# Prefix states of a linear attention summed in PSUM, and the positive part of its rows computed by ScalarE

## The chip, the cores and the metric

One core of a Trainium2 chip runs one program: four layers on x of 4 x 1024 tokens by 128 features. The metric is device time in microseconds (us) of one execution. TensorE (PE) multiplies matrices into the eight banks of PSUM, VectorE (DVE) and ScalarE (ACT) read PSUM and SBUF, GpSimd (POOL) works on SBUF, SyncE (SP) issues the DMAs. The engines run their own instruction lists and meet at semaphores.

## The reference, cut to what matters

The change lies in the last layer, in the stage that projects its normalised input. The linear attention of that layer is computed chunk by chunk, with a state S and its normaliser z carried along the tokens (here C is 128 tokens, H is 16 heads, E is 8):

```python
q = jax.nn.elu(q * np.float32(E ** (-0.5))) + np.float32(1.0001)
k = jax.nn.elu(k) + np.float32(1.0001)
...
def step(carry, inp):
    S, z = carry
    qi, ki, vi = inp
    A = jnp.einsum('bhce,bhde->bhcd', qi, ki) * tril
    num = jnp.einsum('bhce,bhef->bhcf', qi, S) + jnp.einsum('bhcd,bhdf->bhcf', A, vi)
    den = jnp.einsum('bhce,bhe->bhc', qi, z) + A.sum(-1)
    o = num / (den[..., None] + 1e-06)
    S = S + jnp.einsum('bhce,bhcf->bhef', ki, vi)
    z = z + ki.sum(2)
    return ((S, z), o)
```

elu(x) + 1.0001 is exp(min(x, 0)) + max(x, 0) + 1e-4, and so the kernel computes it: a negative part (`low`), its exponential, and a positive part.

## The kernel before

The stage is the function `l3_project`. The tokens go through it in eight chunks of 512 (`NC` = 8, k = 0 to 7), each of four tiles of 128 (`CH` = 4, t = 0 to 3). A sequence of 1024 tokens is two chunks, u = 0 and u = 1, so the state starts from zero at even k and carries over at odd k. Each engine has a list of stages with a lag, and `lagged` writes them out: in turn i an engine does the stage with lag l for chunk i - l. What a chunk costs in the steady part is therefore one turn of the slowest engine, or of the slowest ring of engines that wait for one another.

- DVE, per turn: `add_states` (lag 3), `norm` (lag 0), `features` (lag 2). `features` takes the keys and values of the chunk from banks 4 and 5 (`kv32`, L2712), makes `klow`, the value copies and `kf` (L2717 to L2724), then the linear query and key rows (i = 2, 3) from banks 1 and 2: `low` (L2736), the positive part into `f32` (L2738), the sum with the exponential (L2742), the addition of 1e-4 (L2744), the bf16 part and the rest (L2747, L2748). Then the windowed values (L2752) and the clipped projection (L2760). `add_states` masks the four tile products by head (`outer`, L2777) and adds them one after another to `states` (L2783).
- PE, per turn: `tile_products` (lag 3, one product of `kf` and `vaug` for each tile, L2891), `turn` (lag 1, two transposed copies of the input, L2845, L2850), `linear` (lag 2, the rows i = 2, 3, L2856, and then keys and values, L2866), `state_sums` (lag 3, L2903, L2904), `others` (lag 2: the clipped projection, L2874, L2875, the rows i = 0, 1, again L2856, and the windowed values, L2883).
- ACT, per turn: `keep` (lag 1), `keep_state_sums` (lag 3, L2828, L2829), `rows` (lag 2: exponential of `klow`, L2808, of the two `low`, L2811, then the windowed rows, L2819, L2820).
- POOL splits each row into three bf16 parts (L2667 to L2671) once DVE or ACT has handed it over, and SP stores them. The next stage starts behind a barrier of all engines.

The waits that tie the turn together: PE's rows i = 0, 1 wait until DVE has taken the rows i = 2, 3 out of banks 1 and 2 (`taken_l`); PE's keys and values wait until DVE has taken the tile products out of banks 4 and 5 (`outer_taken`); PE's `state_sums` wait for `states_ready`; DVE's `k_features` addition (L2724) waits for ACT's exponential of `klow`.

Of the kernel before, what the change touches and what calls it, by code (L numbers as in the profile page):

```python
# [9 lines left out]
ACT = mybir.ActivationFunctionType  # L10
# [3 lines left out]
P = 128  # L14
# [4 lines left out]
CH = 4  # L19
# [2537 lines left out]
def l3_project(pr):  # L2557
# [6 lines left out]
    with ExitStack() as ctx:  # L2564
# [21 lines left out]
        kv32 = pr.sb(ctx, "kv32", [P, CH, 2 * D])  # L2586
# [3 lines left out]
        states = pr.sb(ctx, "states", [P, CH + 1, SC])  # L2590
        outer = pr.sb(ctx, "outer", [P, CH, SC])
# [12 lines left out]
        rows_w, rows_l = S("windowed_rows_ready", 2), S("linear_rows_ready")  # L2604
        taken_l = S("linear_rows_taken", 2)
        low_ready, low_exp = S("low_ready"), S("low_exp")
        va_sum, va_taken = S("va_sum", 2), S("va_taken", 1)
        kv_sum, kv_taken = S("kv_sum"), S("kv_taken", 1)
# [3 lines left out]
        outer_sum, outer_taken = S("outer_sum"), S("outer_taken", 1)  # L2612
        states_ready = S("states_ready")
# [6 lines left out]
        with nc.Block() as block:  # L2620
# [59 lines left out]
            def _(v):  # L2680
# [10 lines left out]
                for e in (va_taken, kv_taken, y_taken, outer_taken):  # L2691
                    v.sem_inc(e.sem, 1)
                v.sem_inc(taken_l.sem, 2)
# [12 lines left out]
                def features(k, u, j):  # L2706
                    c = Chain(v, dv)
                    c.base = k * 18

                    v.wait_ge(kv_sum.sem, kv_sum.at(k))  # L2710
                    for half in range(2):
                        c.step(v.tensor_tensor(kv32[:, 2 * half:2 * half + 2],  # L2712
                                               pr.ps[:, 4 + half].rearrange("p (t c) -> p t c", t=2),
                                               bkv[:].unsqueeze(1).broadcast_to([P, 2, 2 * D]), ALU.add))
                    c.wait()
                    v.sem_inc(kv_taken.sem, 1)
                    v.tensor_scalar(klow[:], kv32[:, :, 0:D], 0.0, None, ALU.min).then_inc(klow_ready.sem, 1)  # L2717
                    c.step(v.tensor_copy(vaug[:, :, 0:D], kv32[:, :, D:]))
                    c.step(v.tensor_copy(pr.vs[:, ds(j * H, H), u * CH:(u + 1) * CH, 0:E],
                                         kv32[:, :, D:].rearrange("p t (h e) -> p h t e", e=E)))  # L2720
                    c.step(v.tensor_scalar(kf[:], kv32[:, :, 0:D], 0.0, 1e-4, ALU.max, ALU.add))
# [5 lines left out]

                    v.wait_ge(out_sum.sem, out_sum.at(k - 1))
                    for i in (2, 3):  # L2730
                        n = k * 4 + i - 2
                        ps = pr.ps[:, 1 + i % 2]

                        v.wait_ge(split.sem, split.at(n - 4))
                        v.wait_ge(row_sum.sem, row_sum.at(n))
                        v.tensor_scalar(low[:, i - 2], ps, bqk[:, i:i + 1], 0.0, ALU.add, ALU.min)\  # L2736
                            .then_inc(low_ready.sem, 1)
                        c.link(v.tensor_scalar(f32[:, i], ps, bqk[:, i:i + 1], 0.0, ALU.add, ALU.max))  # L2738
                        v.sem_inc(taken_l.sem, 1)
                    for i in (2, 3):  # L2740
                        v.wait_ge(low_exp.sem, low_exp.at(k * 2 + i - 2))
                        c.link(v.scalar_tensor_tensor(out=f32[:, i], in0=f32[:, i], scalar=SCALE if i == 2 else 1.0,  # L2742
                                                      in1=low[:, i - 2], op0=ALU.mult, op1=ALU.add))
# [3 lines left out]
                        c.link(v.tensor_copy(parts[:, u, i, 0], f32[:, i]))  # L2747
                        c.link(v.tensor_tensor(rest[:, i - 1], f32[:, i], parts[:, u, i, 0], ALU.subtract))  # L2748
                        v.sem_inc(rows_l.sem, 1)
# [13 lines left out]
                    assert c.n == 18  # L2763

                def add_states(k, u, j):
                    c = Chain(v, state_steps)
                    c.base = k * 7

                    v.wait_ge(out_sum.sem, out_sum.at(k - 1))
                    if u == 0:  # L2770
                        c.step(v.memset(states[:, 0], 0.0))
                    else:
                        c.step(v.tensor_copy(states[:, 0], states[:, CH]))

                    v.wait_ge(outer_sum.sem, outer_sum.at(k))
                    for half in range(2):
                        c.step(v.tensor_tensor(outer[:, 2 * half:2 * half + 2],  # L2777
# [3 lines left out]
                    v.sem_inc(outer_taken.sem, 1)  # L2781
# [3 lines left out]
                    assert c.n == 7  # L2785

                lagged(v, (3, add_states), (0, norm), (2, features))

            @block.scalar
            def _(act):  # L2790
# [3 lines left out]
                act.sem_inc(rows_w.sem, 2)  # L2794
                act.wait_ge(loaded, 16 * NW)

# [9 lines left out]
                def rows(k, u, j):  # L2806
                    act.wait_ge(klow_ready.sem, klow_ready.at(k))
# [26 lines left out]
            def _(pe):  # L2834
                pe.wait_ge(loaded, 16 * NW)
                pe.wait_ge(ready, 7)
# [22 lines left out]
                def linear(k, u, j):  # L2859
# [4 lines left out]
                    pe.wait_ge(outer_taken.sem, outer_taken.at(k - 1))  # L2864
# [5 lines left out]
                def others(k, u, j):  # L2870
# [6 lines left out]
                    rows(k, u, 2, taken_l, k * 2)  # L2877
                    rows(k, u, 3, taken_l, k * 2 + 1)
# [8 lines left out]
                def tile_products(k, u, j):  # L2887
# [833 lines left out]
```

## Time and profile before

| | us |
|---|---|
| median of 3 runs (2900.74 to 2905.03) | 2902.41 |
| the profiled execution | 2902.32 |
| its span, first to last instruction | 2900.6 |
| the stage, first DVE instruction on a chunk to the first instruction of the next stage | 2136.70 to 2345.64 |
| DVE busy, mean of seven turns of 23.78 us | 20.65 |
| PE busy, same turns | 17.30 |
| POOL busy, same turns | 11.93 |
| ACT busy, same turns | 6.40 |

### The profile page before, as it was taken

The numbers are of one execution on the slowest core, as the hardware profiler recorded it, in microseconds if no ns is written. First come the engines' busy times: TensorE is split into PE (matmuls) and PEld (weight loads), VectorE is DVE, ScalarE is ACT, GpSimd is POOL, SyncE is SP. The second block draws the span as 40 slices with busy tenths as digits, with TensorE's granted clock in tenths as the row PEclk, the third lists the DMA queues.
The fourth block names the chain that finished last, engine by engine and source line by source line (L and its number), as shares of the span: only waits on it lengthen the run. The fifth ranks groups of instructions, "written<-read, shape, count | busy, mean of one in ns | idle before, by whom it ended". The sixth has DMA issues, their size and how long they took to land. (4 is left out here: it accounts for less than half of the span.)

```text
span 2900.6 us, 54348 instructions
## 1 busy us (share of the span) xinstructions
PE 2367.8 (82%) x15865; PEld 1376.3 (47%) x15865; DVE 1805.6 (62%) x4465; ACT 998.8 (34%) x1741; POOL 1320.7 (46%) x1823
## 2 busy tenths in 40 slices
PE   3585999998999982769778889999956769999666
PEld 1253434434344331546556664444434447777435
DVE  5896766667667665445666662333358868888551
ACT  2221444444444440224322222222222225555322
POOL 3546788888888861000011113434425434444331
PEclk9796999999999995889889999999978869999879
DMA  1250111111111107000013004354212224444330
GB/s 64 66 124 27 43 43 46 39 46 45 40 46 42 42 34 196 12 15 1 1 71 55 1 1 97 67 109 73 36 30 71 68 95 150 152 149 150 122 105 29
DMA packets 117295, 188.81 MB, mean 65 GB/s; under 512 B 13571, under 2 KB 41275, under 8 KB 116695
## 3 DMA queue, kind: packets, MB, share of 16 engines
q1 hardware_dynamic: 110590, 177.00, 21.2%
q10 hardware_dynamic: 6624, 10.82, 1.3%
q8 instruction: 41, 0.67, 0.1%
q14 instruction: 40, 0.32, 0.0%
HBM read 131.04 MB, written 56.74 MB: 65 GB/s over the span
## 5 line engine op out<-in xcount | busy, mean ns | idle before, releaser
L797 POOL TENSOR_SCALAR one_hot<-places,slot 128x256 bf16<-128x256 f32 x512 | 461.9, 927 | 13.4 <-POOL slot L794 13.4
L885 DVE CUSTOM_DVE_ANT_0 masked_scores<-banks,band_mask 128x384 bf16<-128x384 f32 (+1 forms) x512 | 253.7, 523 | 194.6 <-PE banks L992 149.9
L1733 DVE SCALAR_TENSOR_TENSOR hidden<-banks,m_b,gelu 128x512 f32<-128x512 f32 x120 | 90.0, 750 | 218.3 <-ACT gelu L1774 218.3
L1774 ACT ACTIVATE gelu<-banks,m_b 128x512 f32<-128x512 f32 x136 | 93.5, 687 | 265.3 <-PE banks L1790 265.3
L3097 ACT ACTIVATE p_windowed<-banks 128x512 f32<-128x512 f32 (+1 forms) x256 | 145.9, 571 | 101.4 <-PE banks L3167 84.4
L1049 PE MATMUL banks<-p_local,v_banded 128*32 128x384 f32 (+2 forms) x1280 | 176.6, 406 | 0.0
L3021 POOL TENSOR_SCALAR_AFFINE_SELECT p_windowed<-p_windowed 128x512 f32<-128x512 f32 x128 | 81.5, 637 | 207.0 <-ACT p_windowed L3097 207.0
L992 PE MATMUL banks<-k_stack,q_stack 72*128 72x384 bf16 (+1 forms) x512 | 143.9, 322 | 26.1 <-DVE q_stack L903 26.0
L890 DVE TENSOR_REDUCE maxima<-banks 128x2 f32<-128x512 f32 x256 | 158.7, 681 | 0.3 <-PE banks L999 0.2
L940 ACT ACTIVATE p_local<-banks 128x768 f32<-128x768 f32 x128 | 96.9, 808 | 164.6 <-PE banks L1032 164.6
L1719 POOL TENSOR_TENSOR hidden_gated<-hidden,m_gates_by_unit 128x512 f32<-128x512 f32 x60 | 76.0, 1267 | 155.3 <-DVE hidden L1733 150.1
L1789 PE MATMUL banks<-xn_turned,m_w 128*128 128x512 f32 x272 | 141.6, 602 | 2.8 <-PEq L84 2.8
L1790 PE MATMUL banks<-xn_turned,m_w 128*128 128x512 f32 x272 | 140.2, 597 | 0.0
L1800 PE MATMUL banks<-hidden_gated,m_w 128*128 128x512 f32 x272 | 138.8, 593 | 1.2 <-POOL hidden_gated L1719 1.2
L3141 PE MATMUL banks<-k_stack,q_stack 72*128 72x256 bf16 (+1 forms) x512 | 124.3, 273 | 14.7 <-DMA k_linear<-k_parts 14.7
L1032 PE MATMUL banks<-q_stack,k_stack 102*128 102x384 bf16 (+1 forms) x512 | 120.5, 317 | 12.7 <-ACT p_top L923 12.0
L3143 PE MATMUL banks<-mask_by_query,ident_b 128*128 128x256 bf16 (+1 forms) x512 | 127.5, 273 | 0.0
L3190 PE MATMUL banks<-p_windowed,v_windowed 128*32 128x256 f32 (+1 forms) x1152 | 124.9, 349 | 2.7 <-POOL p_windowed L3024 2.3
L923 ACT ACTIVATE p_top<-banks 128x1024 f32<-128x1024 f32 x128 | 124.3, 1021 | 1.7 <-PE banks L1026 1.7
L1049 PE MATMUL banks<-p_top,v_selected 128*32 128x512 f32 x512 | 123.3, 603 | 1.4 <-POOL p_local L824 1.4
L1719 POOL TENSOR_TENSOR hidden_gated<-hidden,gates_by_unit 128x512 f32<-128x512 f32 x60 | 76.0, 1266 | 105.9 <-DVE hidden L1733 99.4
L3050 DVE TENSOR_REDUCE maxima<-banks 128x2 f32<-128x512 f32 x192 | 120.5, 678 | 2.6 <-PE banks L3143 2.4
(448 smaller groups left out, 5670.1 us busy)
## 6 DMA issues: line engine op xcount, KB each, us to landing
head_sums<-sums SPq DMA_DIRECT2D x128, 256.0 KB, 2.0
q_stack<-q_parts SPq DMA_DIRECT2D x128, 144.0 KB
k_stack<-k_parts SPq DMA_DIRECT2D x128, 144.0 KB
m_gates_by_unit<-turned_gates SPq DMA_DIRECT2D x4, 3840.0 KB, 25.1
gates_by_unit<-turned_gates SPq DMA_DIRECT2D x4, 3840.0 KB, 25.3
value_sums<-head_sums SPq DMA_DIRECT2D x40, 256.0 KB, 4.8
inverses<-inverse_denominators ACTq DMA_DIRECT2D x40, 256.0 KB, 5.2
q_linear<-q_parts SPq DMA_DIRECT2D x64, 144.0 KB
```

Of the source, the lines that this page charges most:

```text
L797: ins = pool.tensor_scalar(hot[u][:, t], places[:], slot8[:, t:t + 1], None, ALU.is_equal)
L885: v.tensor_tensor_reduce(out=seen[:, t, lo:hi], in0=query_ps(G_LOC[t])[:, lo:hi], in1=mask[:, lo:hi], scale=1.0, scalar=LOW, op0=ALU.add, ...
L890: v.reduce_max(mx[:, 1, t:t + 2], ps.rearrange("p (t k) -> p t k", t=2), AX).then_inc(reduced.sem, 1)
L992: mm = pe.matmul(ps[:, lo:hi], qst[u][0:KQ, t * P:(t + 1) * P], kst[u][0:KQ, (t - 1) * P + lo:(t - 1) * P + hi], start=True, stop=True)
L1049: mm = pe.matmul(out[:, lo * P:hi * P], w, x, start=start, stop=not start, skip_group_check=True)
L1719: pool.tensor_tensor(hidg[:, n % HID], hid[:, n % HID], gb[k % 2][:, n % NE - NS], ALU.mult)\
L1789: pe.matmul(h_ps(n), w1[:, n % NE, 0:P], x, start=True, stop=True)
L1790: pe.matmul(g_ps(n), w1[:, n % NE, P:2 * P], x, start=True, stop=True).then_inc(h_sum, 1)
L1800: pe.matmul(y_ps(k), w2[:, n % NE], hidg[:, n % HID], start=n % NE == 0, stop=False)\
L3097: nc.scalar.activation(p_win[u % 2][:, 2 * g:2 * g + 2].rearrange("p t q -> p (t q)")[:, 0:w], key_ps(u, NT2 + g)[:, 0:w], ACT.Exp, scale= ...
L3143: mm = pe.matmul(s, pr.idb[:], mask_q[:, lo:], start=False, stop=True)
L3190: mm = pe.matmul(value_ps[q, (lo - h * CH) * P:(hi - h * CH) * P], v_win[u][:, t], p_win[u][:, t, (lo - t) * P:(hi - t) * P], start=i < 2, ...
```

## The change

Three things are rearranged in `l3_project`, and nothing outside it.

1. The prefix sums over tiles move from DVE to PE. `prefix_products` gives tile t not one product but the sum of the products of tiles 0 to t, accumulated in its PSUM region, and for odd chunks an identity times the last state of the chunk before ahead of them: 10 fp32 products for an even chunk and 14 for an odd one, where there were 4. DVE then only masks the four sums by head, straight into `states` (`mask_states`); the four additions, the copy or memset of `states[:, 0]` and the buffer `outer` go. `state_sums` reads the state of tile t - 1, or a buffer of zeros.
2. The positive part of the linear rows moves from DVE to ACT: two Relu activations from PSUM, with the query's scale and scaled bias in them, at the head of ACT's `rows`. DVE makes `low` after them. The 1e-4 goes into the addition, so that L2744 has no successor. PE's rows i = 0, 1 now wait for `low_ready`.
3. Keys and values leave PSUM by separate additions, two for the keys (`k32`) and two for the values, straight into `vaug`; the copy L2718 goes. The keys and values of the next chunk wait for `states_ready` where they waited for `outer_taken`.

```diff
                     v.wait_ge(kv_sum.sem, kv_sum.at(k))
-                    for half in range(2):
-                        c.step(v.tensor_tensor(kv32[:, 2 * half:2 * half + 2],
...
+                    def biased(dst, cols):
+                        for half in range(2):
+                            c.step(v.tensor_tensor(dst[:, 2 * half:2 * half + 2, 0:D],
+                                                   pr.ps[:, 4 + half].rearrange("p (t c) -> p t c", t=2)[:, :, cols],
+                                                   bkv[:, cols].unsqueeze(1).broadcast_to([P, 2, D]), ALU.add))
+                        c.wait()
+
+                    biased(k32, slice(0, D))
+                    v.tensor_scalar(klow[:], k32[:], 0.0, None, ALU.min).then_inc(klow_ready.sem, 1)
+                    biased(vaug, slice(D, 2 * D))
...
-                        v.tensor_scalar(low[:, i - 2], ps, bqk[:, i:i + 1], 0.0, ALU.add, ALU.min)\
+                        v.wait_ge(relu_done.sem, relu_done.at(k * 2 + i - 2))
+                        v.tensor_scalar(low[:, i - 2], pr.ps[:, 1 + i % 2], bqk[:, i:i + 1], 0.0, ALU.add, ALU.min)\
                             .then_inc(low_ready.sem, 1)
-                        c.link(v.tensor_scalar(f32[:, i], ps, bqk[:, i:i + 1], 0.0, ALU.add, ALU.max))
-                        v.sem_inc(taken_l.sem, 1)
...
-                        c.link(v.tensor_scalar(f32[:, i], f32[:, i], 1e-4, None, ALU.add))
...
-                def add_states(k, u, j):
+                def mask_states(k, u, j):
...
+                    v.wait_ge(prefix_sum.sem, prefix_sum.at(k))
                     for half in range(2):
-                        c.step(v.tensor_tensor(outer[:, 2 * half:2 * half + 2],
+                        c.step(v.tensor_tensor(states[:, u, 2 * half:2 * half + 2],
...
-                    for t in range(CH):
-                        c.link(v.tensor_tensor(states[:, t + 1], states[:, t], outer[:, t], ALU.add))
                     v.sem_inc(states_ready.sem, 1)
...
                 def rows(k, u, j):
+                    act.wait_ge(out_sum.sem, out_sum.at(k - 1))
+                    act.wait_ge(rows_l.sem, rows_l.at(k * 2 - 1))
+                    for i in (2, 3):
+                        act.wait_ge(row_sum.sem, row_sum.at(k * 4 + i - 2))
+                        nc.scalar.activation(f32[:, i], pr.ps[:, 1 + i % 2], ACT.Relu,
+                                             scale=SCALE if i == 2 else 1.0, bias=bqs[:] if i == 2 else bqk[:, 3:4])\
+                            .then_inc(relu_done.sem, 1)
                     act.wait_ge(klow_ready.sem, klow_ready.at(k))
...
-                    rows(k, u, 2, taken_l, k * 2)
-                    rows(k, u, 3, taken_l, k * 2 + 1)
+                    rows(k, u, 2, low_ready, k * 2)
+                    rows(k, u, 3, low_ready, k * 2 + 1)
...
                     for t in range(CH):
-                        mm = pe.matmul(pr.ps[:, 4 + t // 2, (t % 2) * SC:(t % 2 + 1) * SC], kf[:, t], vaug[:, t],
-                                       start=True, stop=True)
-                    mm.then_inc(outer_sum.sem, 1)
+                        if u:
+                            pe.matmul(to(t), pr.idf[:], states[:, 0, CH - 1], start=t % 2 == 0, stop=False,
+                                      skip_group_check=True)
+                        for s in range(t + 1):
+                            mm = pe.matmul(to(t), kf[:, s], vaug[:, s], start=not u and t % 2 == 0 and s == 0,
+                                           stop=s == t, skip_group_check=True)
+                    mm.then_inc(prefix_sum.sem, 1)
```

On DVE, `features` of one chunk before the change (names: kv is `kv32`, rows is `f32`, banks is PSUM):

```order
L2712 TENSOR_TENSOR kv_429<-banks,bkv 128x512 x2
L2717 TENSOR_SCALAR klow<-kv_429 128x512
L2718 COPY v_aug<-kv_429 128x4x128
L2719 COPY linear_values<-kv_429 128x16x4x8
L2721 TENSOR_SCALAR k_features<-kv_429 128x512
L2724 TENSOR_TENSOR k_features<-k_features,klow 128x512
L2736 TENSOR_SCALAR low<-banks,bqk 128x512
L2738 TENSOR_SCALAR rows_426<-banks,bqk 128x512
L2736 TENSOR_SCALAR low<-banks,bqk 128x512
L2738 TENSOR_SCALAR rows_426<-banks,bqk 128x512
L2742 SCALAR_TENSOR_TENSOR rows_426<-rows_426,low 128x512
L2744 TENSOR_SCALAR rows_426<-rows_426 128x512
```

The same place on DVE with the change (k is `k32`; line numbers are those of the changed kernel):

```order
L2716 TENSOR_TENSOR k_429<-banks,bkv 128x256 x2
L2722 TENSOR_SCALAR klow<-k_429 128x512
L2716 TENSOR_TENSOR v_aug<-banks,bkv 128x2x128 x2
L2724 COPY linear_values<-v_aug 128x16x4x8
L2726 TENSOR_SCALAR k_features<-k_429 128x512
L2729 TENSOR_TENSOR k_features<-k_features,klow 128x512
L2734 TENSOR_SCALAR low<-banks,bqk 128x512 x2
L2738 SCALAR_TENSOR_TENSOR rows_426<-rows_426,low 128x512
L2742 CAST parts<-rows_426 128x512
L2744 TENSOR_TENSOR rest<-rows_426,parts 128x512
```

The two instructions on positive parts have left the list between the two `low`, and the addition behind each sum has gone; four narrower additions stand where two wide ones and a copy stood.

On ACT, the end of one turn before the change, from the copies of the state sums on:

```order
L2828 ACTIVATE state_sums<-banks 128x512
L2829 ACTIVATE state_denominators<-banks 16x512
L2808 ACTIVATE klow<-klow 128x512
L2811 ACTIVATE low<-low 128x512 x2
L2819 ACTIVATE rows_426<-banks,bqk 128x512
```

And with the change:

```order
L2824 ACTIVATE state_sums<-banks 128x512
L2825 ACTIVATE state_denominators<-banks 16x512
L2800 ACTIVATE rows_426<-banks,bq_scaled 128x512
L2800 ACTIVATE rows_426<-banks,bqk 128x512
L2804 ACTIVATE klow<-klow 128x512
L2807 ACTIVATE low<-low 128x512 x2
```

The two Relu stand behind the copies of the state sums and ahead of the exponential of `klow`.

On PE, the products of an odd chunk and what follows them, with the change; before, the first eight rows were the one row `L2891 MATMUL banks<-v_aug,k_features 128x144 x4`:

```order
L2892 MATMUL banks<-states,ident_f 128x144
L2895 MATMUL banks<-v_aug,k_features 128x144
L2892 MATMUL banks<-states,ident_f 128x144
L2895 MATMUL banks<-v_aug,k_features 128x144 x2
L2892 MATMUL banks<-states,ident_f 128x144
L2895 MATMUL banks<-v_aug,k_features 128x144 x3
L2892 MATMUL banks<-states,ident_f 128x144
L2895 MATMUL banks<-v_aug,k_features 128x144 x4
L2841 MATMUL banks<-ident_f,xnc 128x128 x4
L2846 MATMUL banks<-ident_f,x2c 128x128 x4
```

All 14 stand ahead of the transposes of `turn` and of everything that PE does later in the turn.

## Rows read from the trace of the kernel before

**Rows 1.** Seven turns of the stage, 2165.71 to 2332.14: busy us (instructions) by engine.

```profile
sum 166.43, PE 121.12 PEld 73.47 DVE 144.58 ACT 44.83 POOL 83.50; mean PE 17.30 PEld 10.50 DVE 20.65 ACT 6.40 POOL 11.93
```

**Rows 2.** Groups of DVE instructions in the stage: count, busy us, mean ns.

```profile
L2783 DVE TENSOR_TENSOR states<-states,outer 128x144 f32<-128x144 f32 x32 | 24.6, 767 | 2.0 <-DVE outer L2777 0.9
...
L2738 DVE TENSOR_SCALAR rows<-banks,bqk 128x512 f32<-128x512 f32 x16 | 11.9, 742 | 0.0
...
L2712 DVE TENSOR_TENSOR kv<-banks,bkv 128x512 f32<-128x512 f32 x16 | 10.2, 680 | 7.5 <-PE banks L2866 7.4
L2744 DVE TENSOR_SCALAR rows<-rows 128x512 f32<-128x512 f32 x16 | 10.2, 640 | 0.5
...
L2777 DVE TENSOR_TENSOR outer<-banks,own_head 128x288 f32<-128x288 f32 x16 | 6.3, 432 | 0.0
```

**Rows 3.** Timeline, DVE: first hand-over of linear rows, chunk 0 and chunk 7.

```profile
2159.30 0.69 DVE L2748 TENSOR_TENSOR rest<-rows,parts 128x512 f32<-128x512 f32 x1
...
2325.61 0.69 DVE L2748 TENSOR_TENSOR rest<-rows,parts 128x512 f32<-128x512 f32 x1
```

**Rows 4.** Timeline, PE: one turn, start us, us, idle before it.

```profile
2183.30 1.05 PE L2883 MATMUL banks<-wva,chunk 128*128 128x128 f32 x8
2184.19 1.15 PE L2891 MATMUL banks<-v_aug,k_features 128*128 128x144 f32 x8
2185.17 0.60 PE L2845 MATMUL banks<-ident_f,xnc 128*128 128x128 f32 x4
...
2186.95 1.88 PE L2856 MATMUL banks<-chunk,wqk 128*128 128x512 f32 x4
2190.62 1.99 PE L2866 MATMUL banks<-wkv,chunk 128*128 128x256 f32 x8 [1.78 <-DVEq L2781]
2194.06 0.46 PE L2903 MATMUL banks<-rows,states 128*128 128x128 f32 x2 [1.45 <-DVEq L2784]
...
2196.99 0.49 PE L2874 MATMUL banks<-wb,chunk 128*128 128x128 f32 x2
...
2203.46 3.77 PE L2856 MATMUL banks<-chunk,wqk 128*128 128x512 f32 x4 [3.07 <-DVEq L2739]
2207.03 1.09 PE L2883 MATMUL banks<-wva,chunk 128*128 128x128 f32 x8
```

**Rows 5.** Timeline, ACT, same turn.

```profile
2197.28 0.60 ACT L2828 ACTIVATE state_sums<-banks 128x512 f32 x1 [9.34 <-PE banks L2904]
2197.77 0.57 ACT L2829 ACTIVATE state_denominators<-banks 16x512 f32<-16x512 f32 x1
2199.90 0.63 ACT L2808 ACTIVATE klow<-klow 128x512 f32<-128x512 f32 x1 [1.56 <-DVE klow L2717]
...
2205.64 0.69 ACT L2819 ACTIVATE rows<-banks,bqk 128x512 f32<-128x512 f32 x1 [0.58 <-PE banks L2856]
```

**Rows 6.** Timeline, DVE, same turn.

```profile
2200.91 0.69 DVE L2724 TENSOR_TENSOR k_features<-k_features,klow 128x512 f32<-128x512 f32 x1
2201.94 0.75 DVE L2736 TENSOR_SCALAR low<-banks,bqk 128x512 f32<-128x512 f32 x1 [0.34 <-DVE k_features L2724]
2202.61 0.74 DVE L2738 TENSOR_SCALAR rows<-banks,bqk 128x512 f32<-128x512 f32 x1
```

**Rows 7.** Two stretches of that turn: busy us (instructions), then granted clock, DMA.

```profile
2196.99:2200.20 3.21, 3.21 (x17) 2.36 (x16) 3.05 (x6) 1.36 (x3) 2.22 (x3) 1.00 0.35 93
2200.40:2203.46 3.06, 0.00 (x0) 0.00 (x1) 2.58 (x5) 0.77 (x2) 0.00 (x0) 0.50 0.09 25
```

**Rows 8.** Timeline, PE, in a later stage: fp32 products accumulated four to a region.

```profile
2885.02 7.31 PE L3526 MATMUL banks<-w,hidden 128*128 128x128 f32 x64
```

**Rows 9.** Timeline, DMA issues on SP, end of the stage.

```profile
2339.37 1.86 SPq L154 DMA_DIRECT2D k_parts<-parts  x3
2342.93 0.33 SPq L2641 DMA_DIRECT2D state_denominators<-state_denominators  x1
2345.64 0.38 SPq L2975 DMA_DIRECT2D mask_by_query<-in_mask_win_q  x1
```

More of the change, by code:

```diff
@@ L2589, in l3_project @@
         vaug = pr.sb(ctx, "v_aug", [P, CH, SC])
-        states = pr.sb(ctx, "states", [P, CH + 1, SC])
-        outer = pr.sb(ctx, "outer", [P, CH, SC])
+        no_state = pr.sb(ctx, "no_state", [P, SC])
+        states = pr.sb(ctx, "states", [P, 2, CH, SC])
+        bqs = pr.sb(ctx, "bq_scaled", [P, 1])
         st_den = pr.sb(ctx, "state_denominators", [H, 2, CW])
@@ L2603, in l3_project @@
         row_sum, split = S("row_sum"), S("split", 4)
[L2604 to L2605 removed]
+        rows_w, rows_l = S("windowed_rows_ready", 2), S("linear_rows_ready", 2)
+        relu_done = S("linear_rows_relu", 2)
         low_ready, low_exp = S("low_ready"), S("low_exp")
         va_sum, va_taken = S("va_sum", 2), S("va_taken", 1)
[L2608 removed]
+        kv_sum = S("kv_sum")
         klow_ready, klow_exp = S("klow_ready"), S("klow_exp")
@@ L2690, in _ @@
                 c.link(v.tensor_tensor(wb[:], wb[:], wbs[:], ALU.mult))
-                for e in (va_taken, kv_taken, y_taken, outer_taken):
+                c.link(v.memset(no_state[:], 0.0))
+                c.link(v.tensor_scalar(bqs[:], bqk[:, 2:3], SCALE, None, ALU.mult))
+                for e in (va_taken, y_taken, states_ready):
                     v.sem_inc(e.sem, 1)
-                v.sem_inc(taken_l.sem, 2)
+                v.sem_inc(rows_l.sem, 2)
                 def norm(k, u, j):
@@ L2707, in features @@
                     c = Chain(v, dv)
-                    c.base = k * 18
+                    c.base = k * 15
                     v.wait_ge(kv_sum.sem, kv_sum.at(k))
-                    for half in range(2):
-                        c.step(v.tensor_tensor(kv32[:, 2 * half:2 * half + 2],
[L2713 to L2718, printed above, removed]
+                    def biased(dst, cols):
[7 more added lines that the diff above has]
+                    biased(vaug, slice(D, 2 * D))
                     c.step(v.tensor_copy(pr.vs[:, ds(j * H, H), u * CH:(u + 1) * CH, 0:E],
-                                         kv32[:, :, D:].rearrange("p t (h e) -> p h t e", e=E)))
-                    c.step(v.tensor_scalar(kf[:], kv32[:, :, 0:D], 0.0, 1e-4, ALU.max, ALU.add))
+                                         vaug[:, :, 0:D].rearrange("p t (h e) -> p h t e", e=E)))
+                    c.step(v.tensor_scalar(kf[:], k32[:], 0.0, 1e-4, ALU.max, ALU.add))
                     c.wait()
@@ L2794, in _ @@
                 act.sem_inc(rows_w.sem, 2)
+                act.sem_inc(relu_done.sem, 2)
                 act.wait_ge(loaded, 16 * NW)
+                act.wait_ge(ready, 9)
                 def keep(k, u, j):
@@ L2835, in _ @@
                 pe.wait_ge(loaded, 16 * NW)
-                pe.wait_ge(ready, 7)
+                pe.wait_ge(ready, 9)
                 for e in (turned1, turned2, va_sum, y_sum):
@@ L2902, in state_sums @@
                         tile = slice(t * P, (t + 1) * P)
-                        pe.matmul(pr.ps[:, 7, tile], states[:, t, 0:D], f32[:, 2, tile], start=True, stop=True)
-                        mm = pe.matmul(pr.ps[0:H, 3, tile], states[:, t, D:SC], f32[:, 2, tile], start=True, stop=True)
+                        state = states[:, u, t - 1] if t else states[:, 0, CH - 1] if u else no_state[:]
+                        pe.matmul(pr.ps[:, 7, tile], state[:, 0:D], f32[:, 2, tile], start=True, stop=True)
+                        mm = pe.matmul(pr.ps[0:H, 3, tile], state[:, D:SC], f32[:, 2, tile], start=True, stop=True)
                     mm.then_inc(out_sum.sem, 1)
-                lagged(pe, (3, tile_products), (1, turn), (2, linear), (3, state_sums), (2, others))
+                lagged(pe, (3, prefix_products), (1, turn), (2, linear), (3, state_sums), (2, others))
 def l3_attention(pr):
```

34 lines of the change are left out of this document (12 added, 22 removed).

## The prediction

> **What bounds the kernel now.** The change touches one stage, so the first view is the table of stretches, cut at the start of each masking on DVE (L2777): over seven turns DVE is busy 20.65 us of a mean 23.78, PE 17.30, POOL 11.93, ACT 6.40 [rows 1]. Only DVE has almost no slack, and the 3.1 us left to it are hand-overs between its own instructions. The second view, the timeline of PE over one turn, says the same from the other side: PE waits three times for DVE, 1.78 us before the keys and values, 1.45 us before the state sums and 3.07 us before the rows i = 0, 1 [rows 4]. So one turn of DVE is the price of a chunk. Measured between the first hand-over of linear rows of chunk 0 and that of chunk 7 it is (2325.61 - 2159.30)/7 = 23.76 us [rows 3].
>
> The stage ends with DMAs: the last keys are issued until 2341.23, the last denominators until 2343.26, and the next stage's first instruction is at 2345.64, 2.4 us behind the denominators [rows 9].
>
> **What goes from DVE.** Per chunk, from the groups [rows 2]: the four state additions 24.6/8 = 3.07 us, the two positive parts 11.9/8 = 1.49, the two additions of 1e-4 10.2/8 = 1.28. Keys and values now take four additions of half the width. The nearest row for one is the masking, 0.43 us for 288 columns from PSUM, against 0.68 for a wide one: 4 x 0.43 - 2 x 0.68 = 0.36 us more, and the copy that goes pays for it; together I take them at nothing. DVE's turn falls to 20.65 - 5.84 = 14.8 us busy. With the 3.1 us of hand-overs that is 17.9 us. Were DVE still the bound, the chunk would cost that.
>
> **What is late next.** It will not be, because the removed work comes back on PE and ACT in places that DVE's slowness used to hide. Follow the ring that closes after the change, each step priced from one turn:
>
> 1. State sums on PE, 2194.06 to 2196.99: 2.93 us [rows 4].
> 2. The state sums are complete as the clipped projection starts, at 2196.99; ACT's copy starts 0.29 later, the denominators 0.49 after that and last 0.57 [rows 5]: 1.35 us.
> 3. The two Relu, new. No row of before has one; the nearest is ACT's Identity with a bias from the same bank, 0.69 us [rows 5]. Consecutive activations overlap by 0.11 (0.60 us long, next start after 0.49), so 2 x 0.58 = 1.16 us. Bounds: 0.49 and 0.69 each. Their wait for the rows i = 2, 3 is over by then, since PE makes those ahead of the state sums; queued behind them is the exponential of `klow`, for which DVE waits.
> 4. Exponential of `klow` behind them: 0.63 us [rows 5], and about 0.1 to reach DVE.
> 5. DVE's `k_features` addition to the start of `low`: 2201.94 - 2200.91 = 1.03; `low` 0.75; 0.11 to PE, as from the end of the positive part (2202.61 + 0.74 = 2203.35) to 2203.46 [rows 4, 6]: 1.89 us.
> 6. PE's rows i = 0, 1, 2203.46 to 2207.03: 3.57 us, at half clock as now; then windowed values 2183.30 to 2184.19, 0.89 us [rows 4].
> 7. Prefix products. Four cost 2184.19 to 2185.17, 0.98 us, 0.245 each [rows 4]; 10 and 14 cost 2.45 and 3.43, mean 2.94 us. Each now adds onto the region that the one before it wrote. A later stage does that four to a region, 64 rows in 7.31 us or 0.114 a row [rows 8], no more than the 0.12 of products that start afresh, so I add nothing. The other end is the pair of L2874 and L2875, which also shares a region but alternates two shapes of weights: these eight products take 3.21 us, 0.40 each [rows 7]. All prefix products have one shape, so I keep 0.245.
> 8. Transposes with ACT's two copies, 2185.17 to 2186.95, 1.78 us; rows i = 2, 3, 1.88; keys and values, 1.99, which need not wait, since the states are ready soon after step 7 [rows 4]. Then step 1 for the next chunk.
>
> Sum: 2.93 + 1.35 + 1.16 + 0.73 + 1.89 + 3.57 + 0.89 + 2.94 + 1.78 + 1.88 + 1.99 = 21.1 us. That is above DVE's 17.9, so this ring sets the chunk: DVE will stand idle, most of it before the `k_features` addition, for ACT. The clipped projection, 3.21 us of PE [rows 7], lies beside steps 2 to 5 (5.1 us), so PE idles about 1.9 us there.
>
> The gain per chunk is 23.76 - 21.1 = 2.66 us, 18.6 over seven. At the start, chunk 0 has the positive parts and one addition of 1e-4 fewer on its way to the first hand-over, 1.49 + 0.64 = 2.1 us, less about 0.5 for two small set-up instructions on DVE (an estimate from its hand-overs): 1.6. At the end the state additions leave the way to the last denominators, so the keys' DMAs end the stage instead; by the 2.4 us from issue to the next stage, 2343.26 - 2341.23 = 2.0 us come back. Gain 22.2 us. The profiled execution took 2902.32, at 0.1 us of the median of 2902.41, so I forecast 2902.3 - 22.2 = 2880.1, say **2880**.
>
> **Moving Relu to ACT.** The row says that ACT's pass over 512 columns takes 0.69 us and DVE's 0.74 [rows 2, 5]. The Trainium skill (ScalarE: Activation LUTs, Rules for kernel authors) advises VectorE for relu, because VectorE can be up to about three times faster per element, in bf16; this operand is fp32 in PSUM and the trace shows no such ratio. By that rule the two passes would stay on DVE, and the sum would be 1.16 us a chunk shorter on the ring and 1.49 longer on DVE, which still has room for it. The rule therefore speaks against this part of the change, though not for a longer time than before.
>
> **The rivals.** *Full clock.* PE's granted clock now falls in each steady turn: it is 1.00 through the clipped projection, with PE busy throughout, and 0.50 in the idle stretch behind it [rows 7], which is why step 6 takes 3.57 us against 1.88 for the same two products at 1.00. With the idle stretch cut from 3.07 to 1.9 us the clock may hold: 1.7 us less per chunk, 7 x 1.7 = 12 us, 2868. Against it: it falls as the busy projection ends, not after a long rest. The Trainium skill (TensorE: Matmul & The Clock Gate, Part 1) has it that half speed is the default state and activity releases it, which would favour this rival; the trace shows a fall right behind a busy stretch, which does not.
>
> *Dearer accumulation.* At 0.40 a product, 12 products cost 4.8 instead of 2.94: chunk 23.0, 7 x 0.76 + 3.6 = 9 us gained, 2893. The one-shape row speaks against it.
>
> *A slower hand-over or DVE again.* DVE and POOL both work on SBUF, and POOL's 11.9 us [rows 1] will fill more of a shorter turn; the additions L2783, of 144 columns, take 0.77 us on average where maskings of 288 columns take 0.43 [rows 2], which may be such a stretching. If 1.2 us of that, or of the new waits on ACT, land on the ring: 22.3, 7 x 1.46 + 3.6 = 14 us, 2888.
>
> *Slower than before.* The clock stays at 0.50 past the rows, through the windowed values, the prefix products and the transposes. The added products then cost double: 0.89 + 2.94 + about 0.5 of the transposes = 4.3 us more, chunk 25.4, 7 x 1.64 - 3.6 = 8 us lost, 2910. It decides once the ring grows by 22.2/7 = 3.2 us. For it: PE has more to do per chunk and less rest. Against it: in the turn shown the clock is back by the windowed values, eight rows in 0.89 us [rows 4].
>
> **How the numbers follow.** Forecast 0.48, full clock 0.15, slower hand-over or DVE 0.15, dearer accumulation 0.1, slower 0.12. What this kernel's measurement can tell from no change is about 0.2%, 5.8 us, so faster means below 2896.6. The first three are faster; dearer accumulation is half faster, half the same. Of the forecast and the slower hand-over I give 0.05 to "same" for mishaps of both. Faster 0.78, same 0.10, slower 0.12. The range runs from below the full clock, 2866, to beyond the dearer accumulation, 2897; the likeliest case alone is 2873 to 2887.
>
> **What would show it.** Right: maskings on DVE about 21 us apart; DVE idle 2 us or more before the `k_features` addition, released by ACT; Relu of 0.6 to 0.7 us; prefix products near 2.5 us in even and 3.4 in odd chunks; the rows i = 0, 1 at half clock; keys and values no longer waiting for DVE. Wrong: prefix rows of 0.2 us or more apiece at full clock, clock 0.50 over most of a turn, or DVE still without idle time.

## The result and the profile after

The changed kernel takes 2869.48 us (median of 4 runs, 2864.97 to 2875.21) against 2901.57 (4 runs, 2899.19 to 2905.03): a ratio of 0.9884, 95% interval 0.9868 to 0.9900. The gain is 32.1 us, where 22.2 were forecast. The time lies in the stated range of 2866 to 2897, but below the likeliest case of 2873 to 2887, and within 2 us of the 2868 of the rival *full clock*, which did not come; that the two agree is chance. The profiled execution took 2869.81, its span is 2868.1.

Single spans carry a noise that is not the change: in the fourteen profiled executions of this study the code ahead of the stage took 2132.3 to 2141.6 us and the code behind it 546.4 to 555.8, though no kernel touches either. So causes are read from the stage alone. How far one reading of the stage varies, three kernels show in which the turn should be the same (before, keys and values alone, before with eight products more): 207.92 to 209.40 us, and a turn of 23.60 to 23.80. The first hand-over of the linear rows to POOL in chunk 0 and in chunk 7, which answers to [rows 3], from DVE's timeline:

```profile
2158.88 0.69 DVE L2744 TENSOR_TENSOR rest<-rows,parts 128x512 f32<-128x512 f32 x1
...
2300.23 0.69 DVE L2744 TENSOR_TENSOR rest<-rows,parts 128x512 f32<-128x512 f32 x1
```

A chunk takes (2300.23 - 2158.88)/7 = 20.19 us, where it took 23.76. The stage, from DVE's first instruction on a chunk (2138.86) to the next stage (2318.37), falls from 208.94 to 179.51 us: 2.58 of the 29.43 up to the first hand-over, 24.96 in the seven turns, 1.89 in the tail. The two set-up instructions cost 0.37 ahead of it.

The stretches between DVE's maskings (L2768), two of them and the sum of all seven, as in [rows 1]: PE, PEld, DVE, ACT and POOL busy (instructions), granted clock, DMA.

```profile
2164.74:2185.60 20.86, 19.41 (x91) 13.71 (x92) 16.41 (x24) 7.72 (x13) 13.31 (x14) 0.84 0.27 81
2185.60:2206.31 20.71, 17.96 (x87) 12.20 (x85) 16.85 (x24) 8.47 (x14) 12.00 (x12) 0.92 0.26 79
...
sum 141.48, PE 129.06 PEld 88.59 DVE 106.92 ACT 53.65 POOL 84.71; mean PE 18.44 PEld 12.66 DVE 15.27 ACT 7.66 POOL 12.10
```

DVE is not busy for 4.9 us of a turn, and 3.1 of these are waits for PE and ACT, by its groups over the same seven turns; PE is now the busiest. Where DVE waits, its groups in these seven turns show (count, busy us, mean ns, idle before and its releaser):

```profile
L2744 DVE TENSOR_TENSOR rest<-rows,parts 128x512 f32<-128x512 f32 x14 | 14.7, 1050 | 1.2
...
L2768 DVE TENSOR_TENSOR states<-banks,own_head 128x288 f32<-128x288 f32 x14 | 5.8, 452 | 4.1 <-PE banks L2895 3.2 <-DVE y_clipped L2756 0.9
...
L2729 DVE TENSOR_TENSOR k_features<-k_features,klow 128x512 f32<-128x512 f32 x7 | 4.9, 703 | 11.7 <-ACT klow L2804 11.7
```

The wait before the `k_features` addition, 11.7 us in seven turns, is released by ACT, as the forecast had it; with 1.7 us a turn it is a little under the 2 us that were its sign. One turn of the ring on PE, from one chunk's state sums to the next's, as in [rows 4]:

```profile
2190.55 0.38 PE L2908 MATMUL banks<-rows,states 128*128 128x128 f32 x2
...
2193.41 0.49 PE L2870 MATMUL banks<-wb,chunk 128*128 128x128 f32 x2
...
2196.32 0.48 PE L2871 MATMUL banks<-wbias,ones 1*128 1x128 f32 x2
2198.25 3.21 PE L2852 MATMUL banks<-chunk,wqk 128*128 128x512 f32 x4 [1.44 <-DVE low L2734]
2201.25 1.55 PE L2879 MATMUL banks<-wva,chunk 128*128 128x128 f32 x8
2202.64 2.62 PE L2895 MATMUL banks<-v_aug,k_features 128*128 128x144 f32 x20
2205.09 0.60 PE L2841 MATMUL banks<-ident_f,xnc 128*128 128x128 f32 x4
2206.38 0.66 PE L2846 MATMUL banks<-ident_f,x2c 128*128 128x128 f32 x4 [0.69 <-ACT chunk L2790]
2206.87 1.88 PE L2852 MATMUL banks<-chunk,wqk 128*128 128x512 f32 x4
2208.59 1.89 PE L2862 MATMUL banks<-wkv,chunk 128*128 128x256 f32 x8
2210.32 0.38 PE L2908 MATMUL banks<-rows,no_state 128*128 128x128 f32 x2
```

PE rests twice in it, 1.44 us for DVE's `low` and 0.69 for ACT's copy; keys and values no longer wait. And ACT in the 4.84 us between 2193.41 and 2198.25, as in [rows 5]:

```profile
2193.69 0.60 ACT L2824 ACTIVATE state_sums<-banks 128x512 f32 x1 [5.61 <-PE banks L2909]
2194.19 0.57 ACT L2825 ACTIVATE state_denominators<-banks 16x512 f32<-16x512 f32 x1
2194.66 0.67 ACT L2800 ACTIVATE rows<-banks,bq_scaled 128x512 f32<-128x512 f32 x1
2195.24 0.66 ACT L2800 ACTIVATE rows<-banks,bqk 128x512 f32<-128x512 f32 x1
2195.80 0.61 ACT L2804 ACTIVATE klow<-klow 128x512 f32<-128x512 f32 x1
```

Five activations back to back, then DVE's addition at 2196.51 and its `low` at 2197.44.

### The profile page after: what moved, and what is told of

Same layout as the page of the kernel before. It is cut to its first block and busy times, and to the rows that moved or that the text cites. A ratio compares the mean times of both kernels' runs of the same rounds, so it can differ in the third digit from the quotient of the medians.

```text
span 2868.1 us, 54499 instructions
## 1 busy us (share of the span) xinstructions
PE 2369.9 (83%) x15993; PEld 1392.6 (49%) x15993; DVE 1762.3 (61%) x4403; ACT 1007.3 (35%) x1757; POOL 1319.4 (46%) x1823
```

## The experiments

Two theories stood at first. The *ring theory* is the forecast's: DVE sets the turn before, the ring through PE, ACT and the prefix products sets it after. The *additive* rival: each part saves DVE's time by itself, and nothing else comes into play. This table has the main readings of all runs; "stage" is taken as above, "turn" from the first hand-overs of chunks 0 and 7, DVE and PE busy in the mean of seven stretches between maskings. Each ratio is to the runs of the kernel before that were taken beside that kernel's own, so it is a little off the quotient of the medians shown.

| kernel | median us | ratio to before, 95% | turn | DVE | PE | stage |
|---|---|---|---|---|---|---|
| before | 2901.57 | | 23.76 | 20.65 | 17.30 | 208.94 |
| after | 2869.48 | 0.9868 to 0.9900 | 20.19 | 15.27 | 18.44 | 179.51 |
| prefix states alone | 2893.14 | 0.9961 to 0.9985 | 22.37 | 18.98 | 18.41 | 197.82 |
| Relu alone | 2878.52 | 0.9908 to 0.9938 | 21.10 | 18.32 | 17.82 | 189.53 |
| keys and values alone | 2902.38 | 0.9994 to 1.0013 | 23.80 | 20.10 | 17.32 | 209.40 |
| after, positive parts on DVE | 2880.86 | 0.9916 to 0.9943 | 20.71 | 17.09 | 18.52 | 184.86 |
| after, eight products more | 2893.78 | 0.9958 to 0.9981 | 22.36 | 14.92 | 20.84 | 194.79 |
| before, eight products more | 2898.40 | 0.9981 to 1.0009 | 23.60 | 20.67 | 18.98 | 207.92 |
| after, Relu ahead of the copies | 2866.15 | 0.9848 to 0.9901 | 19.13 | 15.77 | 18.16 | 172.07 |
| before, less POOL | 2878.91 | 0.9911 to 0.9952 | 21.09 | 17.57 | 16.71 | 188.68 |
| prefix alone, less POOL | 2874.41 | 0.9890 to 0.9923 | 20.74 | 16.00 | 18.76 | 183.58 |
| after, less POOL | 2868.51 | 0.9860 to 0.9910 | 20.20 | 13.58 | 18.43 | 175.77 |
| Relu ahead, grouped | 2866.99 | 0.9863 to 0.9896 | 19.01 | 15.59 | 16.80 | 171.25 |
| Relu ahead, grouped, less POOL | 2849.76 | 0.9765 to 0.9846 | 16.78 | 13.63 | 15.44 | 152.98 |

**The prefix states alone.** The kernel before with `prefix_products` and `mask_states`; the rest untouched.

```diff
-                    for t in range(CH):
-                        c.link(v.tensor_tensor(states[:, t + 1], states[:, t], outer[:, t], ALU.add))
...
-                lagged(pe, (3, tile_products), (1, turn), (2, linear), (3, state_sums), (2, others))
+                lagged(pe, (3, prefix_products), (1, turn), (2, linear), (3, state_sums), (2, others))
```

> Kernel before with the prefix products and the masking alone; the positive parts, the 1e-4 and the keys and values stay on VectorE as they were. Ring theory: VectorE's turn falls from 23.8 us by 3.4 us busy and about 0.5 us of hand-overs to 19.9, and the ring over TensorE and ScalarE, without the Relu, closes at about 20.1: 20 to 21 us a chunk, 18 to 25 us less than before, about 2880. Rival, that the parts simply add up by VectorE's busy time (3.4 of the 6.2 us removed): about 17 us less, 2885.

Measured: 1.39 us a turn, 11.1 in the stage, and by the ratio 4 to 11 in the whole. Both theories were wrong here. DVE lost 3.09 us of additions and 0.39 of state copies in a turn, but its busy time fell by only 1.67: other instructions had become longer. Two of them, from the groups of the kernel before, and its state additions:

```profile
L2783 DVE TENSOR_TENSOR states<-states,outer 128x144 f32<-128x144 f32 x28 | 21.6, 771 | 1.8 <-DVE outer L2777 0.8
...
L2721 DVE TENSOR_SCALAR k_features<-kv 128x512 f32<-128x512 f32 x7 | 4.0, 568 | 0.0
L2718 DVE COPY v_aug<-kv 128x512 f32<-128x512 f32 x7 | 3.9, 557 | 0.0
```

And with the prefix states alone:

```profile
L2721 DVE TENSOR_SCALAR k_features<-kv 128x512 f32<-128x512 f32 x7 | 8.7, 1236 | 0.0
...
L2718 DVE COPY v_aug<-kv 128x512 f32<-128x512 f32 x7 | 8.3, 1189 | 0.0
```

In the first of these turns POOL's timeline shows it beside them, at the end of its splitting of the rows i = 0, 1 and at its addition to `x`; before, it split these rows beside the state additions. That led to the runs with less POOL, below.

**The Relu alone**, with the 1e-4 folded.

```diff
-                        c.link(v.tensor_scalar(f32[:, i], ps, bqk[:, i:i + 1], 0.0, ALU.add, ALU.max))
...
-                        c.link(v.tensor_scalar(f32[:, i], f32[:, i], 1e-4, None, ALU.add))
...
+                        nc.scalar.activation(f32[:, i], pr.ps[:, 1 + i % 2], ACT.Relu,
+                                             scale=SCALE if i == 2 else 1.0, bias=bqs[:] if i == 2 else bqk[:, 3:4])\
+                            .then_inc(relu_done.sem, 1)
```

> Kernel before with the positive parts on ScalarE and the 1e-4 folded into the sum; state additions stay on VectorE, keys and values as before. Ring theory: VectorE's turn 23.8 - 2.8 busy - 0.5 hand-overs = 20.5, ring with the state additions in it about 20: 20.5 to 21.5 us a chunk, 16 to 22 us less, about 2883, so that this part and the prefix part alone give together more than the whole change gave (32 us). Rival, parts add up: about 14 us less, 2888.

Measured: 2.66 us a turn and 19.4 in the stage; the turn of 21.10 is where the ring theory had it. This part carries more than the other. The two alone save 4.05 us a turn, the whole change 3.57, so in the turn they are not quite additive; in the stage the sums, 30.5 and 29.4 us, hardly differ.

**The keys and values alone.**

```diff
-                    c.step(v.tensor_copy(vaug[:, :, 0:D], kv32[:, :, D:]))
...
+                    biased(k32, slice(0, D))
+                    v.tensor_scalar(klow[:], k32[:], 0.0, None, ALU.min).then_inc(klow_ready.sem, 1)
+                    biased(vaug, slice(D, 2 * D))
```

> Kernel before with only the keys and values taken by four narrow additions and no copy. Both theories: VectorE's busy time changes by less than 0.2 us a chunk; time within 5 us of before. The exponential of klow can start 0.5 us earlier, which VectorE as the bound does not use.

The time does not change, as the forecast took it. DVE's busy time fell by 0.55 us a turn, where less than 0.2 was expected, most of it in the last two turns (19.20 and 19.47 us to 17.77 and 17.67). There DVE waits 3.8 us for ACT's exponential of `klow` instead of 0.6, so in these two turns DVE's own work is not all that binds.

**The positive parts back on DVE**, with the prefix states; the query's scale is multiplied into its weights at set-up.

```diff
-                        v.wait_ge(relu_done.sem, relu_done.at(k * 2 + i - 2))
+                        v.wait_ge(row_sum.sem, row_sum.at(k * 4 + i - 2))
...
+                        c.link(v.tensor_scalar(f32[:, i], pr.ps[:, 1 + i % 2], bqk[:, i:i + 1], 0.0, ALU.add, ALU.max))
+                        v.sem_inc(taken_l.sem, 1)
```

> Changed kernel with the positive parts back on VectorE (the query's scale folded into its weights at set-up, so that the 1e-4 stays folded). Ring theory: the ring loses 1.1 us of ScalarE ahead of the exponential of klow and gains 0.7 to 1.0 us of VectorE ahead of TensorE's rows; VectorE's turn rises to about 19.7: 20 to 21 us a chunk, within 6 us of the changed kernel (2864 to 2876). Rival, that moving the positive part off VectorE is worth its 1.5 us a chunk: 10 us more than the changed kernel, 2880.

Measured: 11.4 us above the changed kernel in the medians, 5.35 of them in the stage (0.52 a turn, 1.69 at the start); the rest lies outside it, where the code is the same but for the set-up. The turn of 20.71 us is within the ring theory's 20 to 21; the median is outside its 2864 to 2876 and at the rival's 2880, but half of that way was made outside the stage. DVE is busy 17.09 us of a turn, and by its groups only 1.5 us of its waits are for PE and ACT: it is near to binding again. The Trainium skill's advice to do relu on VectorE (ScalarE: Activation LUTs, Rules for kernel authors), for which it names a rate in bf16, does not pay here: the passes, fp32 from PSUM, take 0.74 us there against 0.66 on ACT, and DVE's room does not suffice for them without a longer turn.

**Eight products more**, in columns of banks 4 and 5 that nobody reads, behind the products of the changed kernel, and in a second run, with `start=True` and `stop=True`, behind those of the kernel before:

```diff
+                    for s in range(8):
+                        mm = pe.matmul(pr.ps[:, 4 + s % 2, 2 * SC:3 * SC], kf[:, s % CH], vaug[:, s % CH],
+                                       start=False, stop=s > 5, skip_group_check=True)
```

> Changed kernel with eight further fp32 products a chunk behind the prefix products, into columns of the same banks that nobody reads. Ring theory: they lie on the ring, 8 x 0.245 = 1.96 us a chunk, eight chunks: 14 to 16 us more than the changed kernel, about 2884. Rival, that VectorE still sets the turn: less than 4 us more.

> Kernel before with the same eight further products a chunk behind its four. Ring theory: TensorE waits 1.8 us for VectorE right behind, and VectorE's masking starts 4 us after the products end, so they cost nothing: within 4 us of before. Rival, that TensorE's work was already on the path: 14 us more.

Measured: 2.17 us a turn after (15.3 in the stage), which is 8 x 0.245 = 1.96 and a little more; before, PE takes 1.7 us more and the turn does not grow. So PE's products lie on the ring after the change and beside it before. The median is 24.3 us above the changed kernel's, where 14 to 16 were expected; the 9 us beyond the stage are in code that the edit does not touch, and what they come of stays open.

**The Relu and the exponential of `klow` ahead of the copies of the state sums**, with a second buffer for the row that the state sums still read.

```diff
-                lagged(act, (1, keep), (3, keep_state_sums), (2, rows))
+                lagged(act, (1, keep), (2, early), (3, keep_state_sums), (2, rows))
```

> Changed kernel with the two Relu and the exponential of klow placed ahead of the copies of the state sums on ScalarE; the query rows get two buffers, so that the Relu need not wait for the state sums. Ring theory: the stretch from the end of the state sums to TensorE's rows i = 0, 1 (4.8 us) shrinks to the clipped projection (3.2 us) or to VectorE's keys (about 4): 0.8 to 1.6 us less a chunk, 6 to 12 us less than the changed kernel, about 2860. Rival, VectorE as the bound again at 19 to 20 us: less than 3 us less.

Measured: 7.4 us less in the stage, a turn of 19.13, and no wait for ACT is left before DVE's `k_features` addition: ACT's order was on the ring. The median of 2866.15 is the lowest of those that compute all of it, but only 3.3 us below the changed kernel's, and the intervals overlap; that it is better than the changed kernel rests on the stage.

**Less POOL**: the splitting of the rows i = 0, 1 is done on 64 of 512 columns. The lower two parts of the other columns stay zero, so these kernels leave out a part of the values and only serve to measure. In the kernel before, in the prefix states alone, and in the changed kernel:

```diff
+                        W = slice(0, 64 if i < 2 else CW)
...
-                            c.link(pool.tensor_tensor(left, f32[:, i], parts[:, u, i, 0], ALU.subtract))
+                            c.link(pool.tensor_tensor(left[:, W], f32[:, i, W], parts[:, u, i, 0, W], ALU.subtract))
```

> The kernel before, with POOL's splitting of the rows i = 0, 1 done on 64 of 512 columns (the rest of these low parts is set to zero once), so that POOL's work beside the state additions is nearly gone; DVE's instructions are untouched. Contention theory: DVE's SBUF-only instructions are long because POOL works beside them. The state additions then fall from 0.77 us to below 0.45, the product with inner_rstd from 1.31 to about 0.7, and the turn from 23.76 to 20.5 to 22.0 us. Rival, own price: 0.77 us is what an addition of 144 columns costs DVE; it stays within 0.08 of that and the turn within 0.5 us of 23.76.

> The prefix states alone, with POOL's splitting of the rows i = 0, 1 cut in the same way (64 of 512 columns). Contention theory: the prefix states alone gained little because POOL's stretching moved from the state additions to the copies behind them. Without it the copy to v_aug falls from 1.19 to about 0.5 us, k_features' first pass from 1.24 to about 0.5, and the turn from 22.37 to 19.5 to 21.0. Rival, PE as the limit of that kernel: the copies may fall, but the turn stays within 0.5 us of 22.37, since the added products lie on the way to the keys and values.

> The changed kernel, with POOL's splitting of the rows i = 0, 1 cut in the same way. Ring theory: its turn goes through PE and ACT, and DVE waits in it, so a DVE without stretching gives at most 1 us: turn 19.2 to 20.2 after 20.19. Rival, DVE stretched by POOL is still what sets it: the turn falls by 1.5 us or more, to 18.7 or less.

Measured in the kernel before, DVE's groups, the state additions and the product with `inner_rstd` (771 and 1306 ns without this edit):

```profile
L2785 DVE TENSOR_TENSOR states<-states,outer 128x144 f32<-128x144 f32 x28 | 9.4, 337 | 1.8 <-DVE outer L2779 0.8
...
L2705 DVE TENSOR_TENSOR x2c<-xnc,inner_rstd 128x512 f32<-128x512 f32 x5 | 3.5, 693 | 0.5
```

An addition costs at most 0.34 us of its own; 0.43 was POOL's. The turn falls by 2.67 us with no work taken from DVE. In the prefix states alone:

```profile
L2726 DVE TENSOR_TENSOR k_features<-k_features,klow 128x512 f32<-128x512 f32 x7 | 4.8, 693 | 8.5 <-ACT klow L2801 8.5
...
L2723 DVE TENSOR_SCALAR k_features<-kv 128x512 f32<-128x512 f32 x7 | 2.9, 416 | 0.0
```

The first pass of `k_features` is back at 416 ns, the copy to `v_aug` at 592, and DVE begins to wait for ACT: the ring sets in. In the changed kernel DVE loses 1.69 us of busy time and the turn stays at 20.20: DVE is off the ring. (The 3.7 us that its stage is shorter lie in the tail, 14.28 for 18.14 us, where the last keys are stored behind POOL's splitting.) Its wait grows instead:

```profile
L2731 DVE TENSOR_TENSOR k_features<-k_features,klow 128x512 f32<-128x512 f32 x7 | 4.8, 692 | 18.6 <-ACT klow L2806 18.6
```

The Trainium skill (SBUF — State Buffer, Who interferes with whom) says which of DVE's instructions meet GpSimd's: those with two SBUF inputs, and copies, casts and scalar operations in two-port modes, which take turns with it through a shared pair of ports, not those with at most one SBUF input outside these modes. The runs agree: the positive part, read from PSUM, took 742 ns with POOL's work and 743 with less of it, the clipping, also from PSUM, 691 and 692.

**Grouped bias products**, on top of the early Relu: in the clipped projection first the four products with `wb`, then the four with `wbias`.

```diff
-                        pe.matmul(s, chunk1[:, u, t * P:(t + 1) * P], wb[:], start=True, stop=False)
-                        mm = pe.matmul(s, ones[:], wbias[:], start=False, stop=True)
...
+                    for t in range(CH):
+                        mm = pe.matmul(pr.ps[:, 6, t * D:(t + 1) * D], ones[:], wbias[:], start=False, stop=True,
+                                       skip_group_check=True)
```

> The early positive parts, and in the clipped projection the four products with wb first and then the four bias products, in place of one after the other. Price theory: products whose weights alternate between 128 and 1 rows cost 0.40 us each, and in groups of one shape 0.245, so that the eight take about 2.0 us for 3.2; PE's turn of 19.13 us, in which it is busy 18.2, falls by 0.5 to 1.2 us. Rival, DVE already sets that kernel's turn: the eight products get shorter and the turn stays within 0.3 us. If the eight products stay at 3.2 us, the shape is not what makes them dear.

Measured, PE's timeline:

```profile
2215.83 1.16 PE L2876 MATMUL banks<-wb,chunk 128*128 128x128 f32 x8
2216.92 1.15 PE L2879 MATMUL banks<-wbias,ones 1*128 1x128 f32 x8
```

The eight take 2.24 us to the end of their rows, for 3.39 in the changed kernel's turn above (2193.41 to 2196.80), but the turn is only 0.12 less: it is as the rival had it, and the length of PE's work does not set it any more. Which of DVE and the chain through ACT does, the last run asked, with the early Relu, the groups and less POOL together.

> The early positive parts with the grouped bias products, and POOL's splitting of the rows i = 0, 1 cut to 64 of 512 columns as before. If DVE, stretched by POOL, is what sets the turn of that kernel (19.01 us, DVE busy 15.6, PE 16.8), its instructions return to about 13.7 us busy and the turn falls by 1.0 to 1.9 us, to 17.1 to 18.0. Rival, the chain through ACT and the prefix products still sets it, as in the changed kernel, where the same cut moved the turn by nothing: it stays within 0.3 us of 19.0.

Measured: 16.78 us a turn, 2.23 less, more than expected. DVE, stretched by POOL, sets the turn once the ring is shortened: 1.96 us of the 2.23 are DVE's busy time. The surplus fits PE, for which DVE waits 1.04 us a turn where it was 1.61, and whose clock holds longer; no run takes these two apart. Here are two of the stretches between maskings, the second the only one in which the clock falls:

```profile
2189.16:2206.36 17.20, 16.41 (x91) 11.87 (x92) 14.08 (x23) 8.93 (x15) 8.59 (x13) 1.00 0.32 95
...
2223.46:2240.66 17.20, 15.44 (x80) 11.18 (x78) 14.57 (x24) 7.77 (x13) 8.88 (x12) 0.90 0.31 93
```

It is 1.00 in six of the seven; in those the rows i = 0, 1 start at most 0.79 us behind the clipped projection, in the seventh 1.11 behind it.

## Why the prediction was right, and where it was not

**What bounds, before and after: right.** DVE before, the ring after. Products added to PE cost nothing before and 2.17 us a turn after; taking 1.69 us off DVE gives nothing after.

**What goes from DVE: mis-sized.** The forecast took four additions of 0.77 us as 3.07 us gained. Of these 1.35 are the additions' own; 1.7 are POOL's stretching, which in the prefix states alone did not go with them but fell on what DVE did next beside POOL. The forecast saw the 0.77 as a possible stretching, but only as a danger to the ring. In the changed kernel DVE's turn came to 15.27 us busy where 14.8 were forecast, and since DVE waits there for PE and ACT, the error did not reach the time. In the prefix states alone, where DVE still binds, it did.

**The ring, step by step.** The turn shown, of an even chunk, took 19.77 us where the steps sum to 21.1 - 2.94 + 2.45 = 20.6:

| step | forecast | measured |
|---|---|---|
| 1: state sums | 2.93 | 2.86 |
| 2 to 5: ACT's chain, `k_features`, `low` | 5.13 | 4.84 |
| 6: rows i = 0, 1, windowed values | 4.46 | 3.00 + 1.39 |
| 7: prefix products, even (odd) chunk | 2.45 (3.43) | 2.45 (3.43) |
| 8: transposes; rows i = 2, 3; keys and values | 1.78; 1.88; 1.99 | 1.78; 1.72; 1.73 |

The prefix products came out to the hundredth, so accumulation over one region is not dearer. In step 8 the rows and the keys and values were taken from the length of PE's rows, whose modelled tail lies beside the next row; from start to start they are 0.42 us shorter. Step 1, read from start to start, came 0.07 shorter, and the chain through ACT 0.29. Step 6 came near its sum in this turn by luck: the rows were 0.57 us faster than forecast and the windowed values 0.50 slower, since the half clock lay later than in the turn it was read from. In the odd turn ahead of it step 6 took 5.21 us.

**The seven turns: mis-sized, 24.96 for 18.6.** The forecast put 7 x 21.1 = 147.7 us, measured are 141.35. Of the 6.4 us, 1.8 are the transposes, which the last turn has not; 0.5 that four even and three odd chunks' products lie between the two hand-overs, not seven means; the other 4 or so are the steps above, 0.84 in each of the four even turns and 0.2 in each of the odd, in which the state sums stand 21.38 us apart (21.6 forecast).

**Start and end.** 2.58 - 0.37 = 2.2 for 1.6; 1.89 for 2.0. The end is read from SP's timeline, as in [rows 9]:

```profile
2313.44 1.86 SPq L154 DMA_DIRECT2D k_parts<-parts  x3
2315.54 0.39 SPq L2641 DMA_DIRECT2D state_denominators<-state_denominators  x1
2318.37 0.38 SPq L2980 DMA_DIRECT2D mask_by_query<-in_mask_win_q  x1
```

The denominators now stand behind the keys because SP issues in that order: keys, then denominators, then 2.4 us to the next stage. Together 29.1 of the 32.1 us are in the stage; the other 3 lie in untouched code, within what single spans of it vary by.

**The rivals.** *Dearer accumulation* fell with step 7; the 0.40 us of the pair L2874, L2875 goes with its alternating shapes, as the grouped run shows. (The forecast's 3.21 us for these eight is the length of the window that it read; their rows end 3.39 us behind the first start, 0.42 each, and PE's idle time beside the chain is so much shorter.) *Full clock* did not come with the change: the clock still falls once in a turn, and a shorter rest is not enough. With the early Relu, PE goes in four of eight turns through the clipped projection into the rows i = 0, 1 without a rest, and in three of them the clock falls all the same, here inside the projection:

```profile
2198.00:2202.50 4.50, 4.50 (x24) 2.90 (x24) 4.02 (x9) 1.69 (x3) 2.70 (x3) 1.00 0.33 88
2202.70:2209.40 6.70, 6.70 (x17) 4.18 (x17) 5.73 (x8) 3.79 (x6) 2.37 (x3) 0.50 0.01 3
```

In the fourth it holds, and the same rows take 1.98 us:

```profile
2282.18 1.98 PE L2859 MATMUL banks<-chunk,wqk 128*128 128x512 f32 x4
```

With the bias products grouped, in the last two runs, it held in all eight turns with a rest of at most 0.79 us and fell in all eight with one of 0.95 or more. So neither a short rest nor unbroken work was enough with the alternating products; why it held there once stays open.

*Slower*: the clock does stay at 0.50 past the rows, but not for long. Two falls, in an odd and an even turn:

```profile
2175.20:2181.80 6.60, 5.64 (x14) 3.28 (x15) 6.13 (x9) 3.76 (x6) 2.19 (x2) 0.50 0.09 26
...
2199.00:2202.20 3.20, 3.20 (x8) 1.81 (x8) 2.68 (x5) 2.42 (x5) 1.01 (x1) 0.50 0.00 0
2202.20:2215.80 13.60, 12.91 (x74) 9.46 (x74) 10.81 (x16) 4.36 (x9) 10.84 (x12) 1.00 0.31 93
```

Both reach over the windowed values (1.63 and 1.39 us for 0.89) and end before the prefix products. *Slower hand-over or DVE again* did not come: Relu took 0.66 us, and DVE's stretching is hidden.

## What to carry to other kernels

A duration read from a trace is the instruction's own only if nothing worked beside it: before work on DVE is counted as gained, look at what POOL does at that time, since its stretching moves to the next instruction. When a bound engine is relieved, sum the ring that closes behind it from start to start of its steps, and count how many turns hold each step. Parts of a change that relieve the same engine need not add up once another ring takes over (here 4.05 us a turn alone and 3.57 together), so each is worth measuring both alone and taken out.

## What the runs showed of the hardware

POOL's work lengthened DVE's instructions on SBUF by about as much as their own time: 0.34 to 0.77 us for 144 columns, 0.69 to 1.31 for 512. Cutting the splitting of two of four rows, which took POOL from 11.9 to 7.8 us busy a turn, was worth 20 us of the kernel before without an edit on DVE. Products whose weights alternate between 128 and 1 rows took 0.42 us each (eight in 3.39), in groups of one shape 0.28. And with the early Relu the granted clock fell to 0.50 in the middle of an unbroken stretch of PE's work (2202.70, above), while in the run that grouped the products on top of it, it held at 1.00 over a rest of 0.68 us (2201.46 to 2202.14) and fell behind one of 3.23 (before 2221.30).
